# Gathering a spare row of zeros or bias for nodes without an edge, in place of filling the tile before the gather

**Profile.** How to read it: one execution, slowest core, us unless ns; L and a number is a source line. 1 busy time by engine, 2 the same in 40 slices (tenths; PEclk the granted TensorE clock), 3 DMA queues, 4 the chain that set the end, 5 groups by cost and what they waited for, 6 DMA issues and landing times. The chain is left out here.

```text
span 3058.7 us, 48697 instructions
## 1 busy us (share of the span) xinstructions
PE 2269.8 (74%) x11650; PEld 1786.9 (58%) x11650; DVE 1954.4 (64%) x4345; ACT 1258.3 (41%) x2360; POOL 1207.9 (39%) x1490
## 2 busy tenths in 40 slices
PE   4567767620699999896969979999808900399998
PEld 2244446410378888685858868888706700287886
DVE  7133373557477776786846654454598967666887
ACT  0122222432467777554535551111102255434776
POOL 2011112457665554676721122222000067534776
PEclk9698877655599999898989999999958955699999
DMA  7899944567656665787867763222104378655887
GB/s 216 193 251 248 246 126 150 183 202 210 178 184 203 201 200 177 167 149 139 156 190 247 246 230 101 85 82 88 43 0 131 134 242 258 204 164 187 276 269 230
DMA packets 278591, 549.52 MB, mean 180 GB/s; under 512 B 44020, under 2 KB 86702, under 8 KB 270182
## 3 DMA queue, kind: packets, MB, share of 16 engines
q1 hardware_dynamic: 211110, 403.47, 42.6%
q0 software_dynamic: 62736, 139.36, 19.3%
q10 hardware_dynamic: 4656, 5.64, 0.7%
HBM read 395.21 MB, written 193.50 MB: 192 GB/s over the span
## 5 line engine op out<-in xcount | busy, mean ns | idle before, releaser
L1209 PE MATMUL pM<-w_hi,xT_hi 128*128 128x512 f32 (+1 forms) x1766 | 737.0, 417 | 2.7 <-DVE xT_lo L1525 1.9
L1212 PE MATMUL pM<-w_hi,xT_lo 128*128 128x512 f32 (+1 forms) x1766 | 697.9, 395 | 0.0
L1211 PE MATMUL pM<-w_lo,xT_hi 128*128 128x512 f32 (+1 forms) x1766 | 693.6, 393 | 0.0
L1104 POOL DMA_INDIRECT rows<-rows_r,last_D x316 | 344.3, 1090 | 516.1 <-DMA rows_r<-rows 297.7
L1212 PEld LDWEIGHTS pM<-w_hi,xT_lo 128*128 128x128 f32 x1766 | 334.6, 189 | 76.3
L1209 PEld LDWEIGHTS pM<-w_hi,xT_hi 128*128 128x128 f32 x1766 | 336.5, 191 | 60.3 <-DVE xT_lo L1525 4.5
L1211 PEld LDWEIGHTS pM<-w_lo,xT_hi 128*128 128x128 f32 x1766 | 337.7, 191 | 57.3
L1197 PE MATMUL pT<-ident,rows 128*128 128x128 f32 x1112 | 164.9, 279 | 246.2 <-DMA rows<-rows_x,gather_D 199.2
L1172 POOL TENSOR_TENSOR rstd<-ve,half 128x1 f32<-128x1 f32 x316 | 203.6, 644 | 249.2 <-DVE ve L1617 245.0
L1197 PEld LDWEIGHTS pT<-ident,rows 128*128 128x128 f32 x1112 | 137.7, 143 | 279.4 <-issue 247.8
L1197 PE MATMUL pT<-ident,y 128*128 128x128 f32 x656 | 135.0, 326 | 216.0 <-ACT y L1406 193.2
(11 more groups left out here) (286 smaller groups left out, 4618.5 us busy)
## 6 DMA issues: line engine op xcount, KB each, us to landing
rows<-rows_x SPq DMA_DIRECT2D x316, 256.0 KB, 3.2
bases<-in_L_gnn_basis_dram SPq DMA_DIRECT2D x64, 960.0 KB, 10.0
rows_x<-rows SPq DMA_DIRECT2D x237, 256.0 KB
rows_r<-rows SPq DMA_DIRECT2D x80, 256.0 KB
low_bc<-in_x_dram POOLq DMA_DIRECT2D x79, 256.0 KB, 8.3
rows<-in_x_dram SPq DMA_DIRECT2D x79, 256.0 KB, 2.8
rows_a<-rows SPq DMA_DIRECT2D x79, 256.0 KB, 2.7
rows<-rows_a SPq DMA_DIRECT2D x79, 256.0 KB
```

The costliest lines, as they stand in the source:

```text
L1104: pool.indirect_dma_start(out=tile[:, ring.slot(p, step), 0:width], out_offset=None, in_=source, in_offset=bass.IndirectOffsetOnAxis(ap=ta ...
L1209: nc.tensor.matmul(dst[:, 0:width], hi[:, at], high_w(k), start=begin and k == 0, stop=False, skip_group_check=not begin)
L1211: nc.tensor.matmul(dst[:, 0:width], hi[:, at], low_w(k), start=False, stop=False, skip_group_check=not begin)
L1212: last = nc.tensor.matmul(dst[:, 0:width], lo[:, at], high_w(k), start=False, stop=k == k_tiles - 1, skip_group_check=not begin)
```

**Starting point.**

- time, median of 3: 3060.18 us (3059.12 to 3063.23)
- profiled execution: 3060.54 us, span 3058.7 us
- busy PE / PEld: 2269.8 us (74%) / 1786.9 us (58%)
- busy DVE / ACT / POOL: 1954.4 us (64%) / 1258.3 us (41%) / 1207.9 us (39%)
- gathers of N2, N3, N6, N7 (POOL, `last_D`): 316 of 1090 ns on average, 344.3 us
- GpSimd's fills, N3 and N7: 158 of 412 ns, 65.1 us
- DMA: 549.52 MB, 278591 packets
- q1 (plain transfers): 403.47 MB, 42.6% of 16 engines' span
- q0 (GpSimd's transfers, the indirect ones among them): 139.36 MB, 19.3%

**Reference program.**

```python
def _gcn_conv(x, W, b, src, dst, w, n_nodes):       # layer 0, twice; self-loops are appended
    h = x @ W
    ...
    out = jax.ops.segment_sum(h[src] * norm[:, None], dst, num_segments=n_nodes)
    return out + b
...
# layer 2, attention
out = jax.ops.segment_sum(att[:, :, None] * V[senders], receivers, num_segments=n_nodes)
out = msg.reshape(n_nodes, HEADS * DV) @ W_ff.T + b_ff
...
# layer 3
agg = jax.ops.segment_sum(msg, dst, num_segments=n)
mean = agg / jnp.maximum(deg, 1.0)[:, None]
h = mean @ W_l + b + x @ W_r
return h * jax.nn.sigmoid(h)
...
x = _layernorm(x + _L0_gnn_ref(...)); x = _layernorm(x + _L1_gnn_ref(...))
x = _layernorm(x + _L2_gnn_ref(...)); x = _layernorm(x + _L3_gnn_ref(...))
```

**Change tried.** The four tables get one more row, written once ahead of N2: zeros in `r1`, `r2` and `r6`, the bias in `r5`. The index of a node without an edge is clamped to that row. The gather then writes all 128 rows of the tile, and the fills are gone, with what they waited for and what waited for them; where the fill waited for the tile's last reader, the gather now does.

```diff
@@ node tables, in the prologue
             link(nc.vector.tensor_tensor(node_f[:, 0, :], node_f[:, 0, :], mask[:, :], ALU.add))
+            link(nc.vector.tensor_scalar(node_f[:, 0, :], node_f[:, 0, :], float(D_TILES * 128), None, ALU.min))
@@ semaphores
-        prefilled = Tally(sem("prefilled"), ("N3", "N7"))
-        bias_filled = Tally(sem("bias_filled"), ("N2", "N6"))
+        empty_stored = sem("empty_stored")
@@ SyncE
                 elif p == "N2":
                     sp.wait_ge(consts_loaded, 6 * 16)
+                    sp.wait_ge(zero_set, 2)
+                    for table, row in ((X.r1, prod), (X.r2, prod), (X.r5, bff), (X.r6, prod)):
+                        sp.dma_start(table[D_TILES * 128:, :], row[0:1, 0:table.shape[1]]).then_inc(empty_stored, 16)
@@ GpSimd
             nc.gpsimd.memset(zero[:, :], 0.0).then_inc(zero_set, 1)
+            nc.gpsimd.memset(prod[0:1, :], 0.0).then_inc(zero_set, 1)
...
+                if p == "N2":
+                    pool.wait_ge(empty_stored, 4 * 16)
...
                     width = DH if p in ("N2", "N3") else DM
-                    if p in ("N3", "N7"):
-                        if step.c >= 4:
-                            wait(pool, AGG_USED[p].free(p, step, 4))
-                        nc.gpsimd.memset(agg[:, agg_in.slot(p, step), 0:width], 0.0).then_inc(prefilled.sem, 1)
-                    wait(pool, (prefilled if p in ("N3", "N7") else bias_filled).done(p, step))
+                    if step.c >= 4:
+                        wait(pool, AGG_USED[p].free(p, step, 4))
                     gather(p, step, agg_in, agg, width, P.last_D, source)
@@ ScalarE
-                def prefill(step, p=p):
-
-                    if step.c >= 4:
-                        wait(act, AGG_USED[p].free(p, step, 4))
-                    if p == "N2":
-                        source, width = zero[:, 0:1].broadcast_to([128, DH]), DH
-                    else:
-                        source, width = bff[:, :], DM
-                    nc.scalar.activation(agg[:, agg_in.slot(p, step), 0:width], source, ACT.Copy).then_inc(bias_filled.sem, 1)
...
-                if p in ("N2", "N6") and before(p, AGG_USED):
-                    qa = before(p, AGG_USED)
-                    wait(act, AGG_USED[qa].through(qa))
...
                 elif p == "N2":
-                    pipelined(act, n, (0, prefill))
+                    pass
                 elif p == "N3":
                     act.wait_ge(consts_loaded, 6 * 16)
+                    act.wait_ge(empty_stored, 4 * 16)
...
-                    pipelined(act, n, (6, norm_out), (0, prefill))
+                    pipelined(act, n, (6, norm_out))
@@ tables
-        X.r1, X.r2 = (dram(name, D_TILES * 128, DH) for name in ("r1", "r2"))
-        X.v, X.r5, X.r6 = (dram(name, D_TILES * 128, DM) for name in ("v", "r5", "r6"))
+        X.r1, X.r2 = (dram(name, D_TILES * 128 + 1, DH) for name in ("r1", "r2"))
+        X.v = dram("v", D_TILES * 128, DM)
+        X.r5, X.r6 = (dram(name, D_TILES * 128 + 1, DM) for name in ("r5", "r6"))
```

**Estimate beforehand.** TensorE was taken to bound N3 and N7, but not N2 and N6. Added gather traffic of +43 us (N6), +31 (N7), +6 (N2) and 0 (N3) summed to +80 us: 3138 us, range 3070 to 3205.

**Outcome.** Run time stayed within half a per cent, up by 0.28%.

The changed kernel takes 3071.95 us (median of 14 runs, 3066.01 to 3076.91) beside 3063.14 us for the kernel before in the same comparison (14 runs, 3059.12 to 3071.59). The ratio is 1.0028, 95% interval 1.0019 to 1.0037: slower by 0.28%, some 9 us. The prediction had the direction and was far off in size: it said 3138 us and a range of 3070 to 3205 us, and it expected a loss of 80 us.

The account below looks back on a forecast made before the run.

Parts of the forecast that it names:

- Direction: slower: Whole kernel: added gather traffic outweighs the dropped fills, +80 us in all; slower was given a chance of 0.84.
- The bytes: Gathers of N6: each moved 42 rows of 2 KB and would now move 128, 0.176 MB more.
- N6: +43 us forecast: Node stage N6: added DMA time lengthens the step from 2.33 to 2.9 us, +0.55 us x 79 = +43 us.
- the ceiling of 0.93: N6: DMA share assumed for the changed step, turning 2.67 us of DMA time into a 2.9 us step.
- N6: what the fill was worth: N6: GpSimd waits 17.4 us in 150 us for ScalarE's fill; dropping it saves some 20 us at most.
- N7: +31 us forecast: Node stage N7: DMA overtakes TensorE, the step goes from about 3.2 to 3.6 us, +0.4 x 79 = +31 us.
- N2: +6 us forecast: Node stage N2, rows half as wide: added traffic takes the step from 1.38 to about 1.45 us, +6 us.
- N3: no change forecast: Node stage N3: bound by TensorE, with a DMA share of 0.63, so it holds: 0 us.
- The other side that was named: Queues absorb the rows, N7 stays on TensorE, N6 regains GpSimd's fill wait: about 3043 us; faster given 0.09.

Follow-up runs that it names:

- E1: Not a run: a part of the kernel whose first gather comes ahead of all four node stages, at 566.8 us before the change and 575.7 us after.

**Why the prediction was right in direction and wrong in size.**

The main cause of the measured outcome: about 83 of the 128 rows of every gather (40.4 MB more over 79 gathers in each of four stages, rows of 1 and 2 KB) became reads of one and the same row of a table in HBM. In N2 the gather landed 5.1 us after its issue for it, the latency of the gather became what sets the pace, and the stage took 19.3 us longer (109.0 to 128.3). Against it stood 11.8 us that N6 won (180.5 to 168.7), where the dropped fill was worth more than the traffic cost. With N2 alone left as before the change, the kernel took 3050.2 us, 0.29% less than the kernel before. With the same bytes read from 4, 16 or 128 spare rows, N2 took 112 to 114 us and N6 158 to 160 us, and the kernel was 0.4 to 0.5% faster than before the change.

- **Direction: slower.** Right, with +0.28% (interval +0.19% to +0.37%), but not for the reason given. The prediction put 43 of its 80 us into N6, which became faster, and 31 into N7, which lost 2.5 us. That the total still came out slower rests on a cost of one row in N2 that it did not have; the direction was luck. Its sum of +80 us on 3060.18 us is 3140 us, a little more than the 3138 us that it states.

- **The bytes.** Right. It said that a gather moved 42 of 128 rows and that 0.176 MB would come to each gather of 2 KB rows; in N6 a gather went from 0.086 to 0.260 MB.

- **N6: +43 us forecast, 11.8 us faster.** This is the term that failed most, in two steps. The first is the capacity. A DMA share of 0.89 at 259 GB/s was read as engines nearly full, with no row behind the ceiling of 0.93, so that 0.6 us more of their time had to lengthen the step from 2.33 to 2.9 us. The changed kernel moved 375 GB/s at a share of 1.03 in the same 20 us, and with 128 spare rows N6 moved 381 GB/s on average. The engines' time of a step went from 2.06 to 2.19 us, not to 2.67: the gather's part rose by 0.38 us, while that of the plain transfers fell by 0.25 us for the same bytes (from 3.2 to 2.7 us per MB). A price per MB read off the share was thus no price of moving a byte. The Trainium skill warns of this in "Perfetto Trace Analysis", section "Identifying the Most-Contended Engine": for DMA one is to go by the utilization of HBM, since 16 engines make occupancy misleading; the trace agrees, with 259 GB/s at a share of 0.89 and 375 GB/s at 1.03. The trace of the kernel before had a sign of it: in slices of 3.75 us N6 reached 312 GB/s where its mean was 260. With the fills left in and the traffic added, N6 grew by 13.7 us; with no fill in either kernel the traffic cost 21.7 us, still half of 43.

- **N6: what the fill was worth.** The prediction allowed at most 20 us, from GpSimd's 17.4 us of waits for it in 150 us. It was worth 25.5 us with the traffic there, and 33.5 us without it (180.5 to 147.0 us with the fills dropped and nothing read in their place). The wait that the profile names was only one place where the fill showed. It stood in a loop (sum, fill, gather, landing, sum), and on ScalarE, which works in order, it took 613 ns a step, next to the last operation of another step, which waited 65.0 us in 150 us for VectorE. In the changed kernel GpSimd no longer waited for a fill, and VectorE waited 19.2 us in 145 us for gathers, where it had been 28.5 in 150; ScalarE's waits grew instead, to 90.9 us, 50.1 of them for stores. Without the fill and without the traffic GpSimd was busy or issuing for 120.5 of 125 us of N6, so there it had become the limit. The runs show what the fill was worth; how much of it came by the loop and how much by ScalarE's order they don't show.

- **N7: +31 us forecast, 2.5 us measured.** The same error of capacity. TensorE was said to be overtaken by DMA at 3.6 us a step; it stayed busy 19.60 of 20 us, with 316 GB/s beside it. The 2.5 us were there in both kernels with one spare row and no fill (243.9 and 243.8 us) and gone with 4, 16 or 128 rows (241.4 to 241.8 us, 241.4 before the change).

- **N2: +6 us forecast, +19.3 us measured.** The term came from added bytes, at a price per byte, and left out the latency of a gather. Before the change GpSimd's issuing set the pace: a gather of 1.07 us and 0.30 us of issue make 1.37 of a step of 1.40 us. A gather landed 3.4 us after its issue when it skipped the rows, 4.2 or 4.3 us with 4 to 128 spare rows, and 5.1 us with one, for the same bytes as with 128. Around the ring of four tiles, issue, landing and sum (1.0 + 5.1 + 0.43 us) are 6.5 us, 1.63 us a step, and 1.64 were measured. With several rows the same sum gives 1.43 us, hardly more than the issuing, and the stage lost 3 to 5 us, about what the prediction had said.

- **N3: no change forecast, 1.7 us less measured.** Right: TensorE stayed busy 20.00 of 20 us. The memset that GpSimd lost there was worth 2 us at most.

- **The other side that was named** (the queues absorb the rows, N7 stays on TensorE, N6 gets the fill back; about 3043 us): the chance of a faster kernel was put at 0.09, too low, on the strength of the share. With 4 spare rows the kernel took 3044.59 us, and N6 took 20.2 us less than before the change, N7 the same. That the number fits is in part luck: the queues did not absorb the rows for nothing (N6 took 147.0 us without them and 160.3 us with 4 spare rows), and the fill was worth more than its 17 to 20 us. That one row could cost more than many was not in the prediction at all, for either side.

What stays open: why one row is slow. The runs show that four rows side by side are enough to be rid of it, in tables of 1 KB rows and of 2 KB rows (2 or 3 rows were not run); they don't show which part of the memory path the reads wait at. Nor is it settled why N2's first sum came 2 to 9 us later in all traces of changed kernels than in the one trace of the kernel before; E1's first gather moved with it, and the sum of the stages accounts for most of the difference of the medians (19.3 - 11.8 + 2.5, less 3.0 us between N2 and N6, N3 among them: 7 of 9 us).

**What to carry to other kernels.**

A default row for gathers can be a good trade for a fill in a stage that the fill holds back (N6 went from 180.5 to 160.3 us with 4 spare rows), but give it several copies: pointing each partition at one of four spare rows instead of one turned a loss of 0.28% into a gain of 0.54%, with the same bytes. Before DMA is called full, look at the highest GB/s that the same stage reaches in short slices (312 here, with a mean of 260), not at the busy share, and take even that as no ceiling (381 were reached). A step in a ring is priced around the loop (issue, landing, reader, and the fill where there is one) and set beside the pace of the engine that issues, not read from the one wait that names it.

**What the runs showed of the hardware.**

- Many reads of one row in HBM: gathers with some 83 of 128 rows from the same 1 KB row landed 5.1 us after issue and took 0.74 us of the 16 engines (5.0 and 0.69 us from 675 to 755 us); with those rows from 4, 16 or 128 rows they landed after 4.2 to 4.3 us and took 0.50 to 0.51 us, and with those rows skipped after 3.4 us and 0.16 us.
- A gather that skips rows by its bound sends the same number of packets: 62736 in the gathers' and scatters' queue with and without 40.4 MB of rows. In N6, some 79 packets a gather either way. Skipped rows save bytes, but no packets.
- The DMA engines' busy share in N6 was 0.89 at 259 GB/s and 1.03 at 375 GB/s. The Trainium skill has, in "DMA: Bandwidth & Descriptors", section "Specifications", about 358 GB/s as the limit of HBM for each core; the average of 381 GB/s over 130 us of N6, on a single core, is above it, so for this kernel it was no ceiling. The page's section "Bandwidth" has that figure as what each core gets when both cores of a pair stream, and gives more for a core alone; the trace agrees.
